# Activation in place in PSUM, gating read from PSUM, transposes one step ahead, layer-2 down products behind all up chunks

### What is the reference?

```python
def _ln(x):
    mu = jnp.mean(x, axis=-1, keepdims=True)
    var = jnp.mean(jnp.square(x - mu), axis=-1, keepdims=True)
    return (x - mu) * jax.lax.rsqrt(var + EPS)
emb = jnp.dot(jax.nn.silu(t), ada_w) + ada_b
shift_msa, scale_msa, gate_msa, shift_mlp, scale_mlp, gate_mlp = jnp.split(emb, 6, axis=-1)
norm = _ln(x) * (1.0 + scale_msa[:, None]) + shift_msa[:, None]
h = jax.nn.gelu(jnp.dot(norm, ssm_w1) + ssm_b1, approximate=False)
ssm_out = jnp.dot(h, ssm_w2) + ssm_b2
x = x + gate_msa[:, None] * ssm_out
norm2 = _ln(x) * (1.0 + scale_mlp[:, None]) + shift_mlp[:, None]
hf = jax.nn.gelu(jnp.dot(norm2, ff_w1) + ff_b1, approximate=True)
ff_out = jnp.dot(hf, ff_w2) + ff_b2
x = x + gate_mlp[:, None] * ff_out
```

### What was edited?

Gelu reads and writes the same PSUM bank, and the split of h reads PSUM, one chunk of 512 columns at a time. VectorE multiplies ps_down by the gate; the down bias multiplied by the gate (gated_bias) is computed as 8 rows, stored, loaded back broadcast like the gates, and added by GpSimd to the residual rows after their normalisation. xhat, norm, h and branch have two buffers by step. VectorE normalises groups of steps 0 and 1 (before: 0, 2, 5, 6, 7), ScalarE those of 2 to 7 (before: 1, 3, 4). TensorE runs all up chunks of step i, then the transposes of step i + 1, then all down products of step i - 1. The first up projection runs by halves of its columns. Loads are issued in another order, and all loops are unrolled. The diff, cut to its core:

```diff
-        xhat = sb("xhat", [P, TILES, D])
+        xhat = sb("xhat", [P, 2, TILES, D])
-        norm_hi = sb("norm_hi", [P, NG, KD, GT], F32R)
-        norm_lo = sb("norm_lo", [P, NG, KD, GT], F32R)
-        h = sb("h", [P, MMAX, GT])
-        h_hi = sb("h_hi", [P, MMAX, GT], F32R)
-        branch = sb("branch", [P, HALVES, CT, D])
-        gated_bias = sb("gated_bias", [P, HALVES, D])
+        norm_hi = sb("norm_hi", [P, 2, KD, GT], F32R)
+        norm_lo = sb("norm_lo", [P, 2, KD, GT], F32R)
+        h_hi = sb("h_hi", [P, 2, MMAX, GT], F32R)
+        branch = sb("branch", [P, 2, HALVES, CT, D])
+        gated_bias = sb("gated_bias", [P, 2 * B, D])
...
-        ps_tr = [psum(f"ps_tr{k}", [P, GT]) for k in range(KD)]
+        ps_tr = [psum(f"ps_tr{hb}", [P, KD, HT]) for hb in range(HALVES)]
...
@@ sync: every load is issued first; then, for both layers
+            def spread(n, which, rows, ready, stored, dst, loaded):
+                sp.wait_ge(ready, n + 1)
+                sp.dma_start(gate_scratch[:, n, which, :], rows[:, n, :]).then_inc(stored[n], 16)
+                sp.wait_ge(stored[n], 16)
+                for q in range(2):
+                    part = slice(B // 2 * q, B // 2 * (q + 1))
+                    sp.dma_start(dst[:, B * n + part.start:B * n + part.stop, :],
+                                 gate_scratch[part, n, which, :].rearrange("(a b) f -> a b f", a=1
+                                                                           ).to_broadcast([P, B // 2, D])
+                                 ).then_inc(loaded[2 * n + q], 16)
...
             for n in range(2):
-                store_gates(n)
-                broadcast_gates(n)
+                spread(n, 0, gate_rows, gates_ready, gates_stored, gate, gates_loaded)
+                spread(n, 1, gated_bias_rows, gated_bias_ready, gated_bias_stored, gated_bias, gated_bias_loaded)
@@ scalar
+            def gelu(i, m):
+                n = layer_of(i)
+                act.wait_ge(up_done, chunk(i, m))
+                for hb in range(HALVES):
+                    b = HALVES * group_of(i) + hb
+                    area = ps_up[bank(i, m)][:, cols_of(hb)]
+                    act.activation(area, area, (ACT.Gelu, ACT.Gelu_apprx_tanh)[n],
+                                   bias=up_bias[n][:, m, b:b + 1]).then_inc(gelu_done, 1)
+
+            def split_h(i, m):
+                if i > 1:
+                    act.wait_ge(down_done, half_count(i - 2, HALVES - 1))
+                act.wait_ge(gelu_done, HALVES * chunk(i, m))
+                act.activation(h_hi[:, i % 2, m, :], ps_up[bank(i, m)][:, :], ACT.Identity).then_inc(h_hi_ready, 1)
...
+            hidden_pair(5, 0)
+            hidden_pair(5, 2)
+            split_norm(6)
+            normalise(7)
@@ vector
+            def split_h(i, m):
+                dve.wait_ge(h_hi_ready, chunk(i, m))
+                dve.tensor_tensor(h_lo[:, i % 2, m, :], ps_up[bank(i, m)][:, :], h_hi[:, i % 2, m, :].bitcast(F32),
+                                  ALU.subtract).then_inc(h_lo_ready, 1)
+
+            def apply_gate(i, hb):
+                if i > 1:
+                    dve.wait_ge(residual_done, half_count(i - 2, hb))
+                dve.wait_ge(down_done, half_count(i, hb))
+                row = HALVES * i + hb
+                dve.tensor_tensor(branch[:, i % 2, hb, :, :], ps_down[hb][:, :, :],
+                                  gate[:, row:row + 1, :].to_broadcast([P, CT, D]), ALU.mult).then_inc(gated, 1)
...
+            split_norm(3, 0)
+            split_norm(3, 1)
+            ln_stats(4, whole)
+            apply_gate(1, 0)
+            split_h(2, 0)
+            ln_offset(4)
+            apply_gate(1, 1)
+            split_h(2, 1)
@@ gpsimd
+            def add_bias(i):
+                pool.wait_ge(xhat_ready[i], TILES)
+                for hb in range(HALVES):
+                    row = HALVES * i + hb
+                    dst = xres[:, group_of(i), tile_span(hb), :]
+                    pool.tensor_tensor(dst, dst, gated_bias[:, row:row + 1, :].to_broadcast([P, CT, D]), ALU.add
+                                       ).then_inc(bias_added, 1)
+
+            def add_branch(i, hb):
+                pool.wait_ge(bias_added, half_count(i, hb))
+                pool.wait_ge(gated, half_count(i, hb))
+                dst = xres[:, group_of(i), tile_span(hb), :]
+                pool.tensor_tensor(dst, dst, branch[:, i % 2, hb, :, :], ALU.add).then_inc(residual_done, 1)
...
+            pool.wait_ge(gated_bias_loaded[0], 16)
+            add_bias(0)
+            add_bias(1)
+            add_branch(0, 0)
+            add_branch(0, 1)
+            inverse_std(4, 0)
+            add_branch(1, 0)
+            add_branch(1, 1)
@@ tensor
+            transpose_xhat(0, 0)
+            modulation(0, SHIFT, ps_shift[0], shift_summed)
+            transpose_xhat(0, 1)
+            pe.wait_ge(w_up_hi_ready[0], 1)
+            first_up_half(0)
+            pe.wait_ge(shift_ready, 1)
+            pe.wait_ge(scale_ready, 1)
+            shift_product(0)
+            first_up_half(1)
+            first_up_rest()
...
+            up(2, 0)
+            up(2, 1)
+            transpose_xhat(3, 0)
+            transpose_xhat(3, 1)
+            down(1, 0)
+            down(1, 1)
...
+            up(5, 0)
+            up(5, 1)
+            up(5, 2)
+            up(5, 3)
+            transpose_xhat(6, 0)
+            transpose_xhat(6, 1)
+            pe.wait_ge(w_down_hi_ready[1], 1)
+            pe.wait_ge(w_down_lo_ready[1], 1)
+            down(4, 0)
+            down(4, 1)
```

More of the change, by code:

```diff
@@ L219, in broadcast_gates @@
[L219 to L225, removed]
@@ L241, in _, with load_ada @@
[L241 to L248, removed]
+            def load_ada(n, s):
+                sp.dma_start(ada_sb[:, n, s], ada_w[:, n, s]).then_inc(ada_loaded[n][s], 16)
@@ new lines, in _ @@
+            load_x(0)
+            load_x(1)
+            load_ada(0, SCALE)
+            sp.dma_start(bias_cols[:, :], biases).then_inc(biases_loaded, 16)
+            load_w(w_up[0], w1, w_up_loaded[0])
+            load_ada(0, SHIFT)
+            load_x(2)
+            load_ada(0, GATE)
+            load_x(3)
+            load_w(w_down[0], w2, w_down_loaded[0])
+            load_ada(1, SCALE)
+            load_ada(1, SHIFT)
+            load_x(4)
+            load_x(5)
+            load_ada(1, GATE)
@@ L278, in _ @@
             act.activation(table_probe[:, 1:2], minus_half[:, 0:1], ACT.Gelu)
[L280 to L314, removed]
-                    for hb in range(HALVES):
-                        cols = slice(HT * hb, HT * (hb + 1))
-                        b = HALVES * (i - NG * layer) + hb
-                        act.activation(h[:, m, cols], ps_up[m][:, cols], func,
-                                       bias=up_bias[layer][:, m, bass.ds(b, 1)]).then_inc(gelu_done[m], 1)
@@ new lines, in _ @@
+            gelu(0, 1)
+            split_norm(1)
+            split_h(0, 0)
+            split_h(0, 1)
+            normalise(2)
+            gelu(1, 0)
+            gelu(1, 1)
+            split_norm(2)
+            split_h(1, 0)
+            split_h(1, 1)
+            split_weight(w_up_hi[1], w_up[1], w_up_loaded[1], w_up_hi_ready[1])
+            normalise(3)
+            gelu(2, 0)
+            gelu(2, 1)
+            split_norm(3)
+            split_h(2, 0)
+            split_h(2, 1)
+            normalise(4)
@@ L367, in _, with ln_stats @@
-            with act.Fori(NG + 1, LAST) as i:
-                wide_step(i)
-            wide_step(LAST, last=True)
+            hidden_pair(4, 2)
+            split_norm(5)
+            normalise(6)
+            hidden_pair(5, 0)
+            hidden_pair(5, 2)
+            split_norm(6)
+            normalise(7)
+            hidden_pair(6, 0)
+            hidden_pair(6, 2)
+            split_norm(7)
+            hidden_pair(7, 0)
+            hidden_pair(7, 2)
         @block.vector
         def _(dve):
-            def ln_sums(layer, i, tiles=range(TILES)):
-                g = i - NG * layer
+            def ln_stats(i, halves):
+                tiles = range(CT * halves.start, CT * halves.stop)
@@ new lines, in _ @@
+            split_norm(4, 1)
+            apply_gate(2, 0)
+            ln_stats(5, whole)
+            apply_gate(2, 1)
+            split_h(3, 0)
+            ln_offset(5)
+            split_h(3, 1)
+            split_h(4, 0)
+            split_h(4, 1)
+            ln_stats(6, whole)
+            split_h(4, 2)
+            ln_offset(6)
+            split_h(4, 3)
+            split_norm(5, 0)
+            split_norm(5, 1)
+            apply_gate(3, 0)
+            apply_gate(3, 1)
+            dve.wait_ge(gates_loaded[2], 16)
@@ new lines, in _ @@
+            dve.wait_ge(gates_loaded[3], 16)
+            split_h(5, 0)
+            split_h(5, 1)
+            ln_stats(7, whole)
+            split_h(5, 2)
+            ln_offset(7)
+            split_h(5, 3)
+            split_norm(6, 0)
```

(161 more changed lines are left out.)

506 lines of the change are left out of this document (212 added, 294 removed).

### What does the profiler show before the change?

One profiled execution on the slowest core, in us unless ns is written; L12 is line 12 of the kernel. 1 busy time (PEld: TensorE's weight loads), 2 busy tenths in 40 slices (PEclk: granted clock), 3 DMA queues, 4 the chain that ended last, 5 costly groups with the idle time before them and its releaser, 6 DMA issues.

```text
span 99.5 us, 1805 instructions
## 1 busy us (share of the span) xinstructions
PE 92.4 (93%) x584; PEld 79.8 (80%) x584; DVE 79.4 (80%) x182; ACT 59.0 (59%) x127; POOL 65.3 (66%) x54
## 2 busy tenths in 40 slices
PE   5999999999999969997999699999999999999960
PEld 4678785998698939985987389898998989899960
DVE  0587865999994998999399999799929891819991
ACT  5546669858788484993997007944099463564000
POOL 5064822637995899494994909458299999793800
PEclk9998599999999999999999999999999999999999
DMA  1999999193001910000000000000202000232053
GB/s 43 337 321 336 400 409 364 36 305 110 0 0 58 335 35 7 0 0 0 0 0 0 0 7 0 0 0 0 105 0 105 0 0 19 93 108 110 0 204 112
DMA packets 6792, 9.85 MB, mean 99 GB/s; under 512 B 872, under 2 KB 3704, under 8 KB 6784
## 3 DMA queue, kind: packets, MB, share of 16 engines
q1 hardware_dynamic: 6608, 9.73, 27.9%
q0 software_dynamic: 32, 0.02, 0.1%
q10 hardware_dynamic: 144, 0.01, 0.1%
HBM read 7.64 MB, written 2.11 MB: 98 GB/s over the span
## 4 chain that ended last, share of the span: by engine, by line
PE 40%; DVE 31%; POOL 16%; issue 6%; DMA 3%; ACT 2%; DVEq 0%; ACTq 0%
DVE xhat L413 9%; POOL branch L584 7%; PE ps_up L669 7%; PE ps_up L670 6%; POOL xres L589 6%; PE ps_down L692 6%; PE ps_down L694 6%; PE ps_down L693 6%; DVE norm_lo L425 6%; PE ps_up L679 5%; DVE stats L382 5%; DVE branch L444 3%; PE ps_tr L657 3%; DMA xres<-in_x_dram 3%; DVE xres L562 2%
## 5 line engine op out<-in xcount | busy, mean ns | idle before, releaser
L318 ACT ACTIVATE h<-ps_up,up_bias 128x256 f32<-128x256 f32 x48 | 19.7, 485 | 18.6 <-DVE h_lo L436 14.3
L584 POOL TENSOR_TENSOR branch<-branch,gate 128x512 f32<-128x512 f32 x14 | 22.7, 1619 | 10.0 <-DVE branch L444 9.9
L692 PE MATMUL ps_down<-w_down_hi,h_hi 128*128 128x256 f32 x80 | 23.0, 288 | 1.3 <-DVE h_lo L436 1.3
L436 DVE TENSOR_TENSOR h_lo<-h,h_hi 128x512 fp32r<-128x512 f32 x22 | 21.6, 1010 | 2.2 <-ACT h_hi L328 2.2
L694 PE MATMUL ps_down<-w_down_hi,h_lo 128*128 128x256 f32 x80 | 22.6, 283 | 0.0
L693 PE MATMUL ps_down<-w_down_lo,h_hi 128*128 128x256 f32 x80 | 22.6, 283 | 0.0
L589 POOL TENSOR_TENSOR xres<-xres,branch 128x512 f32<-128x512 f32 (+1 forms) x14 | 19.6, 1398 | 2.0 <-POOL branch L584 1.2
L669 PE MATMUL ps_up<-norm_hi,w_up_lo 128*128 128x512 f32 (+1 forms) x48 | 20.6, 428 | 0.1
L670 PE MATMUL ps_up<-norm_hi,w_up_hi 128*128 128x512 f32 (+1 forms) x48 | 19.7, 409 | 0.0
L328 ACT ACTIVATE h_hi<-h 128x512 fp32r<-128x512 f32 x24 | 14.3, 632 | 6.4 <-PE ps_down L694 5.8
L382 DVE BATCH_NORM_STATS2 stats<-xres 128x6 f32<-128x256 f32 x32 | 11.7, 411 | 7.4 <-POOL xres L589 4.2
(11 more groups left out here) (65 smaller groups left out, 118.0 us busy)
## 6 DMA issues: line engine op xcount, KB each, us to landing
xres<-in_x_dram SPq DMA_DIRECT2D x8, 256.0 KB, 5.0
gate<-gate_scratch SPq DMA_DIRECT2D x4, 512.0 KB, 4.3
ada_sb<-in_ada_w_dram SPq DMA_DIRECT2D x6, 256.0 KB, 5.7
out_dram<-xres SPq DMA_DIRECT2D x6, 256.0 KB, 2.0
w_up<-in_ff_w_dram SPq DMA_DIRECT2D x1, 512.0 KB, 6.9
w_down<-in_ff_w_dram SPq DMA_DIRECT2D x1, 512.0 KB, 7.4
out_dram<-xres SPq DMA_DIRECT2D x4, 128.0 KB, 1.7
w_up<-in_w_dram SPq DMA_DIRECT2D x1, 256.0 KB, 4.0
```

Source lines behind the costliest of these rows:

```text
L318: act.activation(h[:, m, cols], ps_up[m][:, cols], func, bias=up_bias[layer][:, m, bass.ds(b, 1)]).then_inc(gelu_done[m], 1)
L436: dve.tensor_tensor(h_lo[:, m:m + 2, cols], h[:, m:m + 2, cols], h_hi[:, m:m + 2, cols].bitcast(F32), ALU.subtract).then_inc(h_lo_ready[m ...
L584: pool.tensor_tensor(branch[:, hb, :, :], branch[:, hb, :, :], gate[:, bass.ds(HALVES * i + hb, 1), :].to_broadcast([P, CT, D]), ALU.mult) ...
L692: pe.matmul(dst, h_hi[:, m, rows], w_down_hi[layer][:, m, :], start=(m == 0), stop=False)
```

### What were the times without the change?

| | |
|---|---|
| time, median of 3 runs | 101.99 us (101.32 to 104.83) |
| profiled execution: time, span of its trace | 101.32 us, 99.5 us |
| mean granted TensorE clock | 0.983 |
| busy: PE, DVE, POOL, ACT | 92.4, 79.4, 65.3, 59.0 us |
| chain that ended last, by engine | PE 40%, DVE 31%, POOL 16%, issue 6%, DMA 3% |

### What did the forecast say?

VectorE and GpSimd hand-overs pace it to about 55 us, then TensorE almost alone; of 10 us relief 3 reach the end, profiled 101.3 becomes 98.5, forecast 98.8 us against a median of 102, 8 in 10 between 95.2 and 102.6.

### What happened to the run time?

Change in run time: +13.6%.

The changed kernel takes 116.73 us (median of 12 runs, 114.93 to 118.9) against 102.41 us for the kernel before on the same chips: a ratio of 1.1356, 95% interval 1.128 to 1.1431, so about 14 us slower.

A forecast was written before the change was run, and what follows sets the result against it.

The forecast's parts named there:

- From 55 us on nothing is gained: From about 55 to 90 us the chain is TensorE almost alone; no product is removed, so nothing is gained.
- The change relieves VectorE of 10 us before step 5's up products: Before step 5: about 6 us from fewer normalising passes, about 4 from the split of h; 3 reach the end.
- its prices: On VectorE: twelve of 20 normalising passes of 757 ns leave; the split of h falls from 1010 towards 683 ns.
- GpSimd's load: Kept over the run: 16 bias additions of about 1.4 us replace 14 gate products of 1.6.
- Group 0's residual comes at about 36 us instead of 31: Before layer 2: residual waits for a second broadcast and additions; step 4 about as early or up to 4 us earlier.
- The additions: Before group 0's residual: four bias additions and two branch additions on GpSimd, 8.4 us.
- the pace of 4.3 us: Second broadcast, queued behind the gates': a store and about 4.3 us more before group 0's residual.
- The other side: At step 4's statistics VectorE stalls, holding gating and split of h; 104 us; chance 0.14 of slower by over 2%.

### Why was the prediction wrong?

**The outcome and its cause.** The forecast was 98.8 us (95.2 to 102.6), the measured median 116.73 us against 102.41 before, a ratio of 1.136. The cause is two late hand-overs from GpSimd through VectorE to ScalarE at the change of layers. The larger is of order: the statistics (the mean and variance of the rows of a step) of steps 5 and 6 were placed on VectorE behind work of other steps that itself waits. Those of step 5 began at 50.69 us with their input ready at 46.15. With those statistics moved up and nothing else, the kernel took 107.6 us (ratio 1.055), which gives back 8 of the 13.6 percent. The smaller is late data, the gated bias that the change stores, broadcasts and adds: with layer 1's left out, and its additions with it, the kernel took 111.78 us (1.094), which gives back 4. With both, and step 4's statistics moved up too, it took 101.86 us (0.997), and the whole loss was gone. TensorE's new order, the other large part of the change, was not varied by itself.

**From 55 us on nothing is gained, since TensorE alone sets the end.** Nearly right. From step 5's first up product to the end of the span took 46.7 us before and 44.5 us in the two variants whose statistics run early, so 2.2 us were to be had there. The changed kernel took 48.9 us: step 5's first chunk waited for its low part and then ran at the low clock.

**The change relieves VectorE of 10 us before step 5's up products, and 3 of them reach the end.** This is the step of the prediction that failed, in both halves.

The relief was not there. For the whole run its prices held: the split of h measured 683 ns, and busy time fell from 79.4 to 69.2 us. But up to step 5's first up product VectorE was busy for 42.3 us in the old kernel and 43.6 us in the new. In that stretch the normalising passes fell only from 12 (7.3 us) to 8 (3.5 us), since step 1's came to VectorE while those of steps 2 and 5 left it. And its splits of h rose from 6 (5.5 us) to 11 (7.3 us), since the two of step 0 came over from GpSimd and three of step 4's now run before step 5 begins. GpSimd's load, said to stay, fell from 65.3 to 56.9 us over the run.

And busy time was not the limit. VectorE's turn in the hand-over is set by what stands ahead of the statistics in its program. In the old kernel step 4's statistics stood ahead of norm_lo, and the second half of them waited only for their input (in brackets the idle time before):

```profile
31.28 0.75 DVE L382 BATCH_NORM_STATS2 stats<-xres 128x6 f32<-128x256 f32 x2 [1.39 <-POOL xres L589]
```

The change put them behind norm_lo, and those of step 5 behind a gating too; the prediction put no price on that. Statistics, power (on GpSimd), offset (mean_rstd) and normalisation became one ring with what follows them: transposes and the split of norm before step 5's statistics, gelu and the split of step 4's h before step 6's. The statistics of steps 4, 5 and 6 began at 39.3, 50.7 and 61.8 us, 11 us a turn, where those of the kernel before began at 29.2, 38.6 and 47.3, 9 us a turn.

The Trainium skill, page "PSUM — Partial Sum Buffer", section "Engine vs sequencer instructions", says that the queues of ScalarE, VectorE and GpSimd are strictly first in, first out. The trace agrees: VectorE idled for 3.18 us up to 48.52 us, while statistics whose input had been ready since 46.15 stood further down.

**The relief was also moved, not removed.** The twelve passes went to ScalarE. With both hand-overs repaired VectorE was busy for only 64.7 us in all, and ScalarE for 9.88 and 9.48 us of the two 10 us windows before step 5, which began at 54.7 us instead of 52.8. These 1.9 us offset the 2.2 us gained behind step 5, and even the repaired kernel only ties with the old one.

**Group 0's residual comes at about 36 us instead of 31, and step 4 no later than before.** The residual came at 40.5 us and step 4 began 8.7 us late. That a residual 5 us late would leave step 4 in place was itself unfounded: between the two lie 11.0 us before (31.2 to 42.2) and 10.5 after (40.5 to 51.0), so the lateness passes through almost whole. The additions were sized well (8.6 us against 8.4). The DMA was not: the store behind the gates' broadcasts took 6.69 us where the first took 1.50, and a half-broadcast 5.78 us. I took the pace of 4.3 us from the kernel before, but the widened scratch makes the same broadcast land after about 7: with the rows back at 2 KB apart in the changed kernel the landing was 4.5 to 4.9 us and the time 114.07 us (1.110). The widened layout in the old kernel slowed the landing from 4.3 to 7.1 us and cost nothing (102.25 us, 0.9995).

**The other side: the late gated bias stalls VectorE in order, step 5 starts 2 to 3 us later, 104 us.** The kind was right, the size was not: step 5 began 13.2 us later. It held the wait for the late data, and not the turns that the order adds behind it at steps 5 and 6. Late data alone, given to the old kernel (a second broadcast that GpSimd has to await, first gate product at 34.15 us instead of 25.02), cost 6.7%, 108.81 us.

**The clock.** Not in the prediction. The granted clock fell to half in the new waits: from 60 to 70 us TensorE was busy for 3.7 us, and in 63 to 72 us an up product took 0.43 us instead of 0.23. With products of zeros in the two long waits the kernel took 115.02 us (ratio 1.109 to 1.137, against 1.128 to 1.143 for the changed kernel), and step 5's up products ended 1.8 us earlier: an addition of 1 to 2 us, not a cause. The waits before 26 us were not tried.

### What carries over to other kernels?

When a change reorders engines that run in program order, price every hand-over by the place of its instruction in each queue and by what that neighbour waits for; busy time says only where the limit can't be. Follow the one dependence that crosses the phases (here residual of layer 1 to statistics of layer 2) through the new order first, and keep its steps at the head of each engine's turn. A constant folded into broadcast data is not free if it has to be stored, broadcast and added before the first result can be used: ask when it lands, behind what, and from which addresses.

### What did the runs show of the hardware?

A VectorE instruction of 4 elements per partition can take as long as a GpSimd instruction beside it. mean_rstd took 0.15 us at 49.94 us in the run with early statistics; in the kernel after it took 1.24 us when GpSimd's 1.3 us addition started just before it, and 2.32 us (64.77 to 67.09) beside GpSimd's 2.36 us split of a weight (64.71 to 67.07). Both times it ended with GpSimd's instruction, and the second stood ahead of step 5's norm_lo, for which TensorE then waited. The Trainium skill, page "SBUF — State Buffer", section "SBUF: two separate sides", says that a VectorE operation with two SBUF inputs and a GpSimd operation that reads SBUF share a port pair, and that whichever starts first holds it for its whole instruction and blocks the other. The trace agrees with that here.

It agrees too for the split of h. With both inputs in SBUF its 22 passes on VectorE had a mean of 1010 ns but a median of 688, from 673 to 1787 ns; with one input in PSUM all 24 took 669 to 693 ns. So reading PSUM made no pass faster than the fast ones of before; the long ones are gone.

The same broadcast (four rows of 1 KB in DRAM to 128 partitions, 512 KB) lands after 4.3 to 4.9 us with its rows 2 KB apart and after about 7 us with 4 KB between them, in both kernels. No run here shows why.
